# The bias add waits for the last split, and the third maximum score follows the transposes

### What is the reference?

```python
xn = layernorm(x)
# attention: c = (xn @ W_to_kv.T) @ W_compress.T, layernorm -> ch
q, k, v = ch @ W_q.T, *split(ch @ W_kv.T)          # q and k with rotary products
attn = softmax(where(causal, q @ k.T * scale, -1e30))
z = (attn @ v) @ W_comp2lat.T
a = z @ W_to_kv + z @ W_out_res.T + b_out_res      # the bias
# experts
shared = silu(xn @ sh_gate) * (xn @ sh_up) @ sh_down
routed = sum over the token's two experts of w * ((silu(xn @ gate) * (xn @ up)) @ down)
out = x + a + shared + routed
```

### Which lines change?

GpSimd's addition of the bias for group n now waits first until VectorE has split all four hidden activations of the shared expert's group s (`h_done` at 4 s + 4). In the second stage, where a tile has three score units, the third one comes after the transposes of tile t + 2 on TensorE, and its maximum after the split of these rows on VectorE.

```diff
--- before.py
+++ after.py
@@ -857,7 +857,9 @@
                 pool.wait_ge(root_chain[per], n + 1)
                 pool.tensor_tensor(rs[:, :], rs[:, :], powers[:, 0, :], ALU.pow).then_inc(done, 1)
 
-            def biased(n, q):
+            def biased(s, n, q):
+                if s is not None:
+                    pool.wait_ge(h_done, 4 * s + 4)
                 if known(n, 0):
                     pool.wait_ge(consts, CONSTS)
                     pool.wait_ge(split_done, 3)
@@ -893,7 +895,7 @@
                     root(n + 1, 0, mvx, rsx, mvx_done, rsx_done)
                 root(n, 1, mvc, rsc, mvc_done, rsc_done)
                 weighted(n, q)
-                biased(n, q)
+                biased(s, n, q)
                 pool.wait_ge(slot_done, n + 1)
                 pool.wait_ge(w_done, n + 1)
                 pool.wait_ge(cleared, 48)
@@ -1139,10 +1141,12 @@
                 if t > 0:
                     down(t - 1)
                 pe.reg_mov(last_buffer, this_buffer)
-                for g in maxima(t):
+                for g in maxima(t)[:2]:
                     max_scores(g, t)
                 if t + 2 < TILES:
                     turn(t + 2)
+                for g in maxima(t)[2:]:
+                    max_scores(g, t)
                 if t == LAST_SLOT + 2:
                     turn_lowest()
                 if FOLD <= t < FOLD + 3:
@@ -1324,10 +1328,12 @@
                 if t == 3:
                     split_low(0, 0)
                     split_low(0, 3)
-                for g in maxima(t):
+                for g in maxima(t)[:2]:
                     reduce_max(g)
                 if t + 2 < TILES:
                     turned(t + 2)
+                for g in maxima(t)[2:]:
+                    reduce_max(g)
                 for n, which in splits[t]:
                     split_low(n, which)
                 hidden_turned(t)
```

### What does the profiler show before the change?

How to read it: one execution, slowest core, us unless ns; L and a number is a source line. 1 busy time by engine, 2 the same in 40 slices (tenths; PEclk the granted TensorE clock), 3 DMA queues, 4 the chain that set the end, 5 groups by cost and what they waited for, 6 DMA issues and landing times. The chain is left out here.

```text
span 1868.0 us, 28098 instructions
## 1 busy us (share of the span) xinstructions
PE 1761.7 (94%) x8509; PEld 1404.2 (75%) x8509; DVE 1147.2 (61%) x2227; ACT 751.9 (40%) x1287; POOL 689.3 (37%) x676
## 2 busy tenths in 40 slices
PE   2799999999999998999999999999999989999998
PEld 1677777777777776777778777777777767777776
DVE  5777767777777653455555555555555436766675
ACT  2322222222222221433333333333333358888885
POOL 0554455545554552333434333333333320111110
PEclk8799999999999999999999999999999999999999
DMA  7666676566567646545554546555445438899896
GB/s 264 219 190 214 217 224 215 195 222 221 188 191 227 207 150 224 165 149 172 174 176 162 174 154 199 176 176 172 162 155 179 161 65 186 192 242 210 204 219 158
DMA packets 149582, 352.59 MB, mean 189 GB/s; under 512 B 19996, under 2 KB 41564, under 8 KB 149472
## 3 DMA queue, kind: packets, MB, share of 16 engines
q1 hardware_dynamic: 96924, 234.59, 37.4%
q0 software_dynamic: 43968, 104.91, 22.0%
q10 hardware_dynamic: 8580, 11.64, 2.2%
HBM read 208.30 MB, written 146.70 MB: 190 GB/s over the span
## 5 line engine op out<-in xcount | busy, mean ns | idle before, releaser
L1351 POOL DMA_INDIRECT expert_rows<-res,ids_all x143 | 149.7, 1047 | 456.6 <-ACT res L1175 447.4
L1294 DVE TENSOR_REDUCE mx<-emb 128x1 f32<-128x512 f32 (+3 forms) x288 | 175.1, 642 | 108.4 <-PE emb L1096 86.5
L69 PE MATMUL egu<-w,rT_0h 128*128 x576 | 186.8, 406 | 1.2 <-DVE rT_0l L1265 1.2
L69 PE MATMUL egu<-w,rT_1h 128*128 x568 | 182.4, 402 | 0.0
L903 POOL DMA_INDIRECT token_list<-tok,slot x128 | 125.1, 977 | 151.7 <-DVE slot L670 115.8
L1547 ACT ACTIVATE ex<-sc 128x1024 f32<-128x1024 f32 (+4 forms) x176 | 144.9, 823 | 57.8 <-PE sc L1492 50.1
L1271 DVE TENSOR_TENSOR eh<-egu,esg 128x256 f32<-128x256 f32 x143 | 60.7, 424 | 174.3 <-ACT esg L1165 174.3
L1346 POOL DMA_INDIRECT rows<-xn_scratch,rows_all x137 | 132.5, 967 | 47.6 <-issue 43.1
L1612 POOL DMA_DIRECT2D base<-expert_rows x32 | 41.3, 1527 | 265.4 <-DMA base<-base_scratch 244.8
L1165 ACT ACTIVATE esg<-egu 128x256 f32<-128x256 f32 x143 | 54.9, 384 | 187.8 <-PE egu L69 184.9
L1491 PE MATMUL sc<-qh,khl 128*128 128x512 f32 (+3 forms) x288 | 112.9, 392 | 9.0 <-DVE last L1592 2.5
(11 more groups left out here) (285 smaller groups left out, 4652.5 us busy)
## 6 DMA issues: line engine op xcount, KB each, us to landing
w<-expert_parts SPq DMA_DIRECT2D x64, 768.0 KB, 8.3
base<-expert_rows POOLq DMA_DIRECT2D x32, 1024.0 KB, 13.3
expert_parts<-ew_h SPq DMA_DIRECT2D x32, 768.0 KB, 3.5
expert_parts<-ew_l SPq DMA_DIRECT2D x32, 768.0 KB, 5.9
x<-x SPq DMA_DIRECT2D x16, 1024.0 KB, 6.3
xn_scratch<-xn SPq DMA_DIRECT2D x16, 1024.0 KB, 6.6
base_scratch<-xb SPq DMA_DIRECT2D x16, 1024.0 KB, 7.4
base<-base_scratch SPq DMA_DIRECT2D x16, 1024.0 KB, 8.0
```

The costliest lines, as they stand in the source:

```text
L69: mm = pe.matmul(dst, w, m, start=(first and i == 0), stop=(last and i == len(terms) - 1))
L1294: dve.tensor_reduce(mx[n % 2][:, j, c:c + 1], mb[g % 2][:, 0:width], AX.X, ALU.max).then_inc(m_red, 1)
L1351: pool.indirect_dma_start(parts_d[:, :], bass.IndirectOffsetOnAxis(ap=ids_all[:, t:t + 1], axis=0), res[t % 2][:, :], None, bounds_check=2 ...
```

### How fast was the old version?

| | before |
|---|---|
| median of 3 runs | 1868.85 us (1866.58 to 1869.12) |
| the profiled execution | 1869.81 us, span 1868.0 us |
| TensorE busy | 1761.7 us (94%) |
| VectorE busy | 1147.2 us (61%) |
| ScalarE busy | 751.9 us (40%) |
| GpSimd busy | 689.3 us (37%) |
| first stage, 60 to 480 us: TensorE busy | 407.23 of 420 us |
| second stage, 560 to 1560 us: TensorE busy | 965.03 of 1000 us |
| granted TensorE clock, mean | 0.985 of full speed |

### What was predicted before the run?

The prediction took TensorE, busy for 94% of the span, as nearly saturated, so time comes only out of its waits. Its terms: 1868.85 - 15 + 1 - 12 = 1843 us, range 1835 to 1857.

### What happened to the run time?

The edit saved 1.5% of the run time.

The changed kernel takes 1840.32 us in the median (1836.64 to 1844.15), the kernel before beside it 1867.71 us: a ratio of 0.9854, 95% interval 0.9828 to 0.988, or 27 us less.

What follows compares the result with a forecast made beforehand.

Steps and rivals of the forecast that it cites:

- 15 of 19.5 us: First stage: with the bias adding behind the split, about 15 of TensorE's 19.5 us waiting for state and activation would go.
- 1 us: First stage: the next x load and expert loads end 3 to 5 us later, needed only next group; cost 1 us.
- 12 us: Second stage: four transposes fill TensorE's wait for the maximum freeing the third score's buffer; 0.44 us in 28 tiles saved.
- strongest way to the other side: First stage: late x and expert loads start each of 14 groups 3 us late, giving 1884 us; chance of slower 0.05.

### Why was the prediction right, and where two of its terms were wrong?

The forecast was 1843 us, in a range of 1835 to 1857; the kernel took 1840.32 us. The forecast took 15 us off for shorter waits on two VectorE subtractions, gave 1 us back for later loads, and took 12 us off for the third score. The total was right, but the first two terms were each much too small and nearly cancelled, which was luck: the same kernel run once more took 1847.78 us, 19 us less than the kernel before instead of 27.

**The main cause.** Before, GpSimd's 7 us of adding the bias ran beside VectorE's subtractions for the state (1.60 us) and the last hidden activation (1.66 us), and TensorE waited for both in every group. Behind the last split they take 0.69 us each. With the adding cut to a quarter of its columns at its old place (the output lacks the rest), so that no load moved later, the first stage went from 624.2 to 598.3 us and the kernel from 1868.2 to 1842.2 us. The transfers weren't the cause: before, the DMA engines moved nothing beside the two subtractions (share 0.00 in 13 of 14 groups), and with both edits and the expert transfers issued ahead of the load of x the DMA share beside them was 0.90 to 1.01 and they still took 0.69 us.

The slowed operations are those that read two SBUF tensors, and the copy to `vs`. The activation product, which reads PSUM and SBUF, took 0.68 us beside the adding as well as without it. The Trainium skill, "SBUF — State Buffer", section "SBUF: two separate sides", says that a VectorE operation with two SBUF inputs and a GpSimd operation that reads SBUF hold a shared port pair in turn, each for a whole instruction, and that DMA transfers don't contend with engines there. This case's traces agree on both: on the second with the 0.69 us at a DMA share of 0.90 to 1.01, on the first with the times at which the instructions end. The additions and subtractions of one group of the kernel before:

```profile
221.13 1.29 POOL L867 TENSOR_TENSOR xb<-x,bias 128x512 f32<-128x512 f32 x1
222.38 1.74 POOL L867 TENSOR_TENSOR xb<-x,bias 128x512 f32<-128x512 f32 x1
```

```profile
221.38 1.60 DVE L650 TENSOR_TENSOR chs<-t,chs 64x512 fp32r<-64x512 f32 x1
223.01 1.66 DVE L691 TENSOR_TENSOR h_l<-ht,h_h 128x512 fp32r<-128x512 f32 x1
```

The first addition ends at 222.42 and the state subtraction at 222.98; the second ends at 224.12 and the activation subtraction at 224.67. Each subtraction ends 0.55 us behind the addition in which it started, and so do all 31 of the state and last activation in this trace that started inside an addition (0.548 to 0.555 us): they do not run slower, they wait for the addition's end. The other way round it is the same: an addition of 1.3 us that starts inside the 128x1536 subtraction takes 2.81 us and ends 1.15 us behind it.

**The term "15 of 19.5 us" of waiting removed.** The mechanism was right, the size wrong: the gross gain is 25.9 us. The prediction summed the waits as the table lists them. TensorE before, around two of them:

```profile
222.18 0.39 PE L69 MATMUL gb<-wd_h,h_l 128*128 128x512 f32 x1
223.03 0.51 PE L436 MATMUL nb<-chs,wqk_h 128*128 128x512 f32 x1 [0.47 <-DVE chs L650]
223.37 0.40 PE L437 MATMUL nb<-chs,wqk_l 128*128 128x512 f32 x1
223.61 0.40 PE L436 MATMUL tb<-chs,wqk_h 128*128 128x512 f32 x1
```

Matmuls in a row start 0.23 us apart though each is listed with 0.40 us. From 222.18 to 223.03 are 0.85 us where 0.23 would do, 0.62 us lost, and the start after the waiting one comes 0.34 us later, another 0.11 us. A listed wait of 0.47 us costs 0.73 us. The others show the same 0.26 to 0.28 us on top of what is listed, whatever the wait's length (1.08 us listed cost 1.35 us). The 28 waits of the 14 steady groups are listed with 9.7 and 6.9 us, 16.6 us in all, and from start to start they lose 24.1 us. The rest of the 25.9 us is the clock: in one step of 43.6 us, two waits of 1.08 and 0.50 us were followed by 3.4 us at 1.2 instead of 2.4 GHz, and the step took 1.8 us more than those around it. In the kernel with a quarter of the adding the clock stayed at full speed there. The stretch before (behind the busy times of the five engines stand the granted clock, the DMA share and GB/s):

```profile
181.80:185.20 3.40, 3.40 (x14) 2.69 (x13) 2.57 (x6) 0.59 (x1) 0.00 (x0) 0.50 0.71 190
```

**The term "1 us" given back.** The prediction said that the later load of x and the expert loads behind it would be wanted only in the next group, and so cost next to nothing. This step failed. SyncE's list is in order: the load of x waits for the end of the adding and went out 31.6 us into a step on average instead of 26.7, the last expert load at 35.0 instead of 30.1 us. Its data then landed after ScalarE was free to cast it: the casts waited 61.6 us in total instead of 21.0, and some of these waits passed through VectorE to TensorE. Against the 598.3 us with no late load the changed kernel's 608.0 us are 9.7 us given back; the same kernel once more gave back 19.8 us (618.1) and took 1847.78 us, the later adding alone, with the third score in its old place, 15.8 us (614.1; that kernel took 1860.9 us). With the expert transfers issued ahead of the load of x the whole of it came back: 598.2 us, and 1832 against 1848 us. The strongest way to the other side named in the prediction, late loads, was thus real in kind: it took up to three quarters of the gross gain, and holding back the load of x by 12 us, with neither edit, cost 80 us (an estimated 20 of them by a lower granted clock).

**The term "12 us" for the third score.** Right. With the third score and its maximum moved and the adding left alone, the kernel went from 1868.2 to 1856.1 us. The third score starts 0.94 us after the second, as before, and the transposes lie in between; three-score tiles went from 6.29 to 5.94 us, 0.35 us each where 0.44 was forecast, over 30 tiles 10.5 us (the forecast counted the 28 that waited). Moving it in TensorE's order and not in VectorE's gave 5.92 us and 1857.3 us. In the profiled execution the second stage gained only 7.8 us, because two early tiles lost 3.8 us to one slow DMA issue on ScalarE's queue. Whether the change has a part in it is open. In this stage an issue on that queue took 1.4 to 2.8 us in all three profiles with both edits, and 1.91 us in the kernel that only held back the load of x, where the same two tiles took 6.36 and 8.32 us; in the other five profiles none took over 1.2 us.

The parts of the 27.4 us between the two profiled spans: 16.2 first stage, 7.8 tiles, 3.4 the rest. Why the attention and the pieces between differ by 0.4 to 1.6 us wasn't looked into; the attention differed by up to 4.6 us among all the kernels run (337.3 to 341.9 us).

### What carries over to other kernels?

Keep GpSimd's elementwise work away from the VectorE operations on the critical path that read two SBUF tensors, and put it beside those that no one waits for; a waiting TensorE costs more than the table of waits lists, so take the loss from start to start of the matmuls, and look whether the granted clock falls behind it. When work that frees a buffer moves later, read on in the list of the engine that loads this buffer: here everything queued behind that load was late too, and moving it ahead was worth 16 us more. Where a transfer just misses its time, the same kernel scatters from run to run, and one median is no measure of the edit.

### What did the runs show of the hardware?

VectorE and GpSimd don't slow each other in proportion, one waits until the other's instruction is over: a 128x512 addition takes 1.3 us alone and 2.81 us when it starts inside the 128x1536 subtraction of VectorE, a 128x128 addition 0.44 to 0.46 us and 1.97 us. The four additions took 7.1 us at the old place and 5.7 us at the new one.

One issue of a DMA on ScalarE's queue took 2.81 us where its neighbours took 0.6. The cast behind it came late, TensorE waited 2.36 us, and its granted clock fell. ScalarE's queue, TensorE, and the stretches around it (the last three columns are granted clock, DMA share and GB/s), in the changed kernel:

```profile
754.85 2.81 ACTq L1187 DMA_DIRECT2D ka<-k_scratch  x1
757.68 0.62 ACTq L1188 DMA_DIRECT2D qa<-q_scratch  x1
```

```profile
762.06 1.18 PE L69 MATMUL edb<-w,hT_1h 128*128 x2 [2.36 <-DVE hT_1l L1279]
```

```profile
755.00:760.00 5.00, 4.70 (x25) 3.45 (x23) 1.80 (x4) 0.97 (x2) 0.71 (x1) 1.00 0.71 218
760.00:765.00 5.00, 2.94 (x9) 2.27 (x9) 1.79 (x4) 1.27 (x4) 2.28 (x2) 0.71 0.31 99
765.00:770.00 5.00, 5.00 (x26) 4.14 (x25) 2.53 (x5) 2.34 (x5) 1.54 (x2) 0.95 0.12 48
```

After the wait the granted clock was 0.71 of full speed over 5 us, that is part of the stretch at 1.2 instead of 2.4 GHz, and one wait of 2.36 us became 3.8 us over the two tiles.
